# Gated recurrence scanned in PSUM in steps of 512, and a reordered front of the bidirectional scans

**Profile.** How to read it: one execution, slowest core, us unless ns; L and a number is a source line. 1 busy time by engine, 2 the same in 40 slices (tenths; PEclk the granted TensorE clock), 3 DMA queues, 4 the chain that set the end, 5 groups by cost and what they waited for, 6 DMA issues and landing times. The chain is left out here.

```text
span 3298.5 us, 29241 instructions
## 1 busy us (share of the span) xinstructions
PE 2573.4 (78%) x8955; PEld 1522.9 (46%) x8955; DVE 2360.9 (72%) x3401; ACT 1333.6 (40%) x2106; POOL 1386.7 (42%) x841
## 2 busy tenths in 40 slices
PE   1887877687787754999578978399997589768499
PEld 0333333332332322666346646377775467523365
DVE  5699798669979975555566575578886668669556
ACT  2644544264454421222243433167774257410222
POOL 1499699449969951111114334100001210024266
PEclk9899899889989886999789989599998789879799
DMA  4244155125505502556100000121210021000021
GB/s 135 41 122 109 20 130 108 29 41 122 109 20 129 109 21 56 138 137 150 33 17 10 16 0 4 36 76 60 76 57 13 3 89 52 17 13 13 11 81 64
DMA packets 86601, 203.32 MB, mean 62 GB/s; under 512 B 12816, under 2 KB 25184, under 8 KB 77920
## 3 DMA queue, kind: packets, MB, share of 16 engines
q1 hardware_dynamic: 85952, 200.63, 24.0%
q0 software_dynamic: 512, 1.05, 0.1%
HBM read 198.76 MB, written 2.88 MB: 61 GB/s over the span
## 5 line engine op out<-in xcount | busy, mean ns | idle before, releaser
L532 DVE TENSOR_TENSOR m1x_HS<-m1x_R,m1x_HS 128x512 fp32r<-128x512 f32 x256 | 175.8, 691 | 69.2 <-ACT m1x_HS L500 64.8
L493 ACT ACTIVATE m1x_R<-m1x_ph,m1s_W 128x512 f32<-128x512 f32 x256 | 176.3, 689 | 107.1 <-PE m1x_ph L308 106.3
L1337 POOL TENSOR_TENSOR t2x_KM<-t2x_KT,t2x_HM 128x2048 f32<-128x2048 f32 x8 | 28.8, 3603 | 434.8 <-ACT t2x_KT L1410 416.6
L1677 POOL TENSOR_TENSOR t3xs_QH<-t3xs_HS,t3xa_Q 128x1536 f32<-128x1536 f32 x16 | 62.0, 3877 | 352.6 <-DVE t3xs_HS L1663 352.6
L829 DVE TENSOR_TENSOR m0x_T<-m0x_S,m0x_pb 128x512 f32<-128x512 f32 x128 | 88.1, 689 | 128.3 <-PE m0x_pb L308 120.8
L2080 PE MATMUL t0x1fs_acc<-t0x1fs_HC,g_ident 128*128 128x512 f32 x256 | 134.1, 656 | 38.2 <-POOL t0x1fs_HC L2161 38.1
L2080 PE MATMUL t0x0fs_acc<-t0x0fs_HC,g_ident 128*128 128x512 f32 x256 | 135.0, 660 | 36.4 <-POOL t0x0fs_HC L2161 36.3
L815 ACT ACTIVATE m0x_S<-m0x_pa 128x512 f32<-128x512 f32 x128 | 76.6, 598 | 213.1 <-PE m0x_pa L308 213.1
L2080 PE MATMUL t0x1bs_acc<-t0x1bs_HC,g_ident 128*128 128x512 f32 x256 | 130.8, 641 | 37.1 <-POOL t0x1bs_HC L2161 37.0
L2080 PE MATMUL t0x0bs_acc<-t0x0bs_HC,g_ident 128*128 128x512 f32 x256 | 130.4, 640 | 35.8 <-POOL t0x0bs_HC L2161 35.7
L2161 POOL TENSOR_TENSOR t0x1bs_HC<-t0x1bs_HS,t0x1bs_CB 128x1024 f32<-128x1024 f32 x64 | 149.2, 2360 | 13.2 <-PE t0x1bs_acc L2080 6.6
(11 more groups left out here) (908 smaller groups left out, 7652.2 us busy)
## 6 DMA issues: line engine op xcount, KB each, us to landing
m0x_GS<-m_gate_rows SPq DMA_DIRECT2D x64, 512.0 KB, 6.6
t0x0fs_CB<-t0x0f_bc_rows SPq DMA_DIRECT2D x32, 512.0 KB, 6.1
t0x0bs_CB<-t0x0b_bc_rows SPq DMA_DIRECT2D x32, 512.0 KB, 6.4
t0x1fs_CB<-t0x1f_bc_rows SPq DMA_DIRECT2D x32, 512.0 KB, 6.3
t0x1bs_CB<-t0x1b_bc_rows SPq DMA_DIRECT2D x32, 512.0 KB, 6.8
m1x_GS<-m_gate_rows SPq DMA_DIRECT2D x16, 1024.0 KB, 4.7
m1s_W<-in_L_w SPq DMA_DIRECT2D x16, 514.0 KB, 3.3
m2x_GS<-m_gate_rows SPq DMA_DIRECT2D x8, 1024.0 KB, 4.7
```

Source lines behind the costliest of these rows:

```text
L493: a.activation(R[:, s % 4, :], ph[s % 4][:, :], ACT.Relu, bias=W[:, e % RAW, weights.cut + c:weights.cut + c + 1]).then_inc(relu_ready, 1)
L532: v.tensor_tensor(HS[:, s % 4, 1, :], R[:, s % 4, :], HS[:, s % 4, 0, :].bitcast(F32), ALU.subtract).then_inc(low_made, 1)
L1337: nc.gpsimd.tensor_tensor(KM[:, i % 2, :, :], keys, spread(HM[:, :], W), ALU.mult).then_inc(km_made, 1)
L1677: nc.gpsimd.tensor_tensor(QH[:, j % 2, 0:SPLIT], HS[:, j % 2, 0:SPLIT], Q[:, 0:SPLIT], ALU.mult).then_inc(qh_pool, 1)
```

**Starting point.**

| | us |
|---|---|
| median of 3 runs (lowest, highest) | 3297.83 (3297.12, 3304.19) |
| the profiled execution's own time | 3300.3 |
| its span | 3298.5 |
| block `t3xg`, first load issued to last memset ended | 2866.6 to 2915.1 |
| block `t3xs`, first product to the end of the last copy | 2917.6 to 3069.2 |
| four blocks `t0x..p`, for instance `t0x0bp` | 354.2 to 404.6 |

**Task.**

```
xc   = silu(causal_conv1d(x))                  # 4 taps
proj = xc @ xpw.T                              # 8 + 16 + 16 rows: dt_r, B, C
dt   = softplus(dt_r @ dpw.T + dpb)
h_t  = exp(dt * A) * h + (dt * xc) * B_t       # 16 states per channel
y_t  = sum over states of h_t * C_t, plus xc * Dskip
```

```
q = x @ Wq * 16 ** -0.5;  k = x @ Wk;  v = x @ Wv;  g = x @ Wg
gk  = log_sigmoid(x @ Wgk1 @ Wgk2 + bgk2) / 16
h_t = exp(gk_t) * h + k_t (outer) v_t          # h: 16 x 32 for each head
o_t = q_t . h_t
out = (normalised o * silu(g)) @ Wo
```

**Change tried.**

**Block `t3xg`**: the loads of the gate come first and have a semaphore of their own; the gate's path (middle rows, z, relu, abs, exp) is computed first, K and Q are projected behind it, and every ScalarE and VectorE instruction covers half of the tokens (1024), so that the halves follow each other through the engines. ScalarE's order is now: MID, MID, (relu, abs, exp) twice, K, K, ln, ln, Q, Q, exp, exp.

**Block `t3xs`**: 64 steps of one unit and one group instead of 16 units. The product with K is written back in place to the PSUM tile `pv[g]`, the scan of 512 tokens reads it there, the multiplication by Q is done by GpSimd alone, HS and QH are rings of four buffers of 512. KV is gone. On TensorE `second(s - 3)` follows `first(s)`. The code is written out without loops. The last copy is four copies of 512.

**Block `t0x..p`**: ScalarE copies the rows of group g - 1 right behind the silus of group g; TensorE's steps of time of the half dh = 1 are issued two groups behind; relu of the half dh = 0 (n = 2, 3) is done by VectorE ahead of its adds; DU of n = 0 and 2 is done by GpSimd.

```diff
@@ gated_recurrence, block t3xs
+                        def first(s):
+                            u, g, c = place(s)
+                            if g == 0:
+                                pe.wait_ge(w_loaded[u % VB], 16 * (u // VB + 1))
+                            if s >= 4:
+                                pe.wait_ge(scanned, s - 3)
+                            pe.matmul(pv[g][:, :], W[:, u % VB, 0:P], XT[:, c], start=True, stop=True).then_inc(v_made, 1)
+                        def second(s):
+                            u, g, c = place(s)
+                            pe.wait_ge(read, s + 1)
+                            pe.matmul(acc[:, g, :], W[:, u % VB, P:2 * P], QH[:, s % 4, :], start=False, stop=False,
+                                      skip_group_check=True).then_inc(summed, 1)
...
+                        for s in range(STEPS + LAG):
+                            if s < STEPS:
+                                first(s)
+                            if s >= LAG:
+                                second(s - LAG)
...
+                        def write(s):
+                            u, g, c = place(s)
+                            dve.wait_ge(v_made, s + 1)
+                            v.tensor_tensor(pv[g][:, :], K[:, c], pv[g][:, :], ALU.mult).then_inc(kv_made, 1)
+                        def scan(s):
+                            u, g, c = place(s)
+                            dve.wait_ge(kv_made, s + 1)
+                            if s >= 4:
+                                dve.wait_ge(read, s - 3)
+                            v.tensor_tensor_scan(HS[:, s % 4, :], DEC[:, c], pv[g][:, :], 0.0, ALU.mult,
+                                                 ALU.add).then_inc(scanned, 1)
+                        write(0)
+                        for s in range(STEPS):
+                            if s + 1 < STEPS:
+                                write(s + 1)
+                            scan(s)
...
+                            pool.wait_ge(scanned, s + 1)
+                            if s >= 4:
+                                pool.wait_ge(summed, s - 3)
+                            nc.gpsimd.tensor_tensor(QH[:, s % 4, :], HS[:, s % 4, :], Q[:, c], ALU.mult).then_inc(read, 1)
@@ mamba_direction, block t0x..p
+                    for n in range(2, 4):
+                        m = n % 2
+                        z = pp[0][:, 2 * m:2 * m + 2, :].rearrange("p g n -> p (g n)")
+                        dve.wait_ge(dt_made, GROUPS + 2 * m + 2)
+                        v.tensor_scalar(DT[:, 0, m * W2:(m + 1) * W2], z, V[:, 0, 5:6], 0.0, ALU.add,
+                                        ALU.max).then_inc(relu_made, 1)
...
+                    for n in (0, 2):
+                        dh = 1 - n // 2
+                        pool.wait_ge(sp_made, n + 1)
+                        nc.gpsimd.tensor_tensor(DU[:, dh, 0:W2], DT[:, dh, 0:W2], XC[:, dh, 0:W2], ALU.mult)
...
                     for g in range(GROUPS):
                         taps(g)
                         if g:
                             rows(g - 1)
+                        if g >= 2:
+                            steps_of_time(1, g - 2)
                     rows(GROUPS - 1)
```

More of the change, by code:

```diff
@@ L1524, in gated_recurrence @@
                 dec_made = sg.sem("dec_made")
-                chain = sg.sem("chain")
+                halves = [slice(h * HALF, (h + 1) * HALF) for h in range(2)]
                 with nc.Block() as block:
@@ L1542, in project @@
                             mm.then_inc(done, 1)
[L1544 to L1549, removed]
+                        pe.wait_ge(mid_loaded, 48)
+                        for h in range(2):
+                            project(pB[0:16, :], W1, XT, h, mid_made)
+                        for h in range(2):
+                            pe.wait_ge(mid_read, h + 1)
+                            project(pA, W2, MID, h, z_made)
+                        pe.wait_ge(loaded, 64)
+                        for h in range(2):
+                            project(pB, WK, XT, h, k_made)
+                        for h in range(2):
+                            pe.wait_ge(z_read, h + 1)
+                            project(pA, WQ, XT, h, q_made)
                     @block.scalar
@@ L1572, in _ @@
+                        for h, s in enumerate(halves):
+                            act.wait_ge(sp_made, h + 1)
+                            a.activation(DEC[:, s], R[:, s], ACT.Exp, scale=-1.0 / 16.0).then_inc(dec_made, 1)
                     @block.vector
@@ L1607, in _ @@
                     def _(sp):
-                        for j in range(VB):
-                            sp.dma_start(W[:, j, :], w["units"][j]).then_inc(w_loaded[j], 16)
-                        with sp.Fori(1, VI // VB) as i:
-                            for j in range(VB):
-                                sp.wait_ge(summed, i * VB + (j + (3 - VB)))
-                                sp.dma_start(W[:, j, :], w["units"][bass.ds(i * VB + j, 1)]
-                                             .rearrange("u p n -> p (u n)")).then_inc(w_loaded[j], 16)
+                        for u in range(VI):
+                            if u >= VB:
+                                sp.wait_ge(summed, GROUPS * (u - VB + 1))
+                            sp.dma_start(W[:, u % VB, :], w["units"][u]).then_inc(w_loaded[u % VB], 16)
@@ L1973, in _ @@
                                          bias=V[:, dh, 4:5]).then_inc(xc_made, 1)
[L1974 to L1977 removed]
+                        if g:
+                            copy_rows(g - 1)
+                    copy_rows(GROUPS - 1)
                     a.activation(AN[:, :, :], AN[:, :, :], ACT.Exp).then_inc(a_made, 1)
```

178 lines of the change are left out of this document (76 added, 102 removed).

**Effect.** New time over old: 0.985, so faster.

| | before | after |
|---|---|---|
| time, median (lowest to highest) | 3297.5 us (3289.4 to 3304.2) | 3244.2 us (3243.4 to 3250.2) |
| profiled execution, its span | 3300.3, 3298.5 us | 3243.4, 3241.6 us |

The ratio is 0.985, with a 95% interval of 0.983 to 0.987: faster by 53 us. Executions differ by 5 us and more in code that no kernel here changes: all that lies ahead of `t3xg`, less the four front blocks, took 2660 to 2671 us in fourteen traces. So the parts are read block by block, each between rows of its own.

What follows compares the result with a forecast made beforehand. Blocks end at barriers, each bound by its own last chain; gains of 16.0 (t3xg), 29.4 (t3xs) and 4 (front blocks) sum to 49.4 us, taking the median from 3297.8 to 3248.4 us; range 3234 to 3266.

Steps and rivals of the forecast that it cites:

- the parts' lower ends: Smallest gains forecast for the parts: t3xg 13.7 us, t3xs 23.1 us, the four front blocks -6 us.
- the tail of 3.2: In t3xs, from the last scan's end through GpSimd, TensorE and a copy of 512: 3.2 us.
- with the overlap 3.59, for two steps: 1.79 a step: In t3xs, the loop's time shared over two steps; a step taken as 1.80 us, for a gain of 29.4 us.
- the loop through GpSimd: In t3xs, from a scan through GpSimd's product and TensorE's passes back to VectorE: longest of three bounds, 1.79 us a step.
- four products with W1 are eight passes, at 0.86 each: In t3xg, W1's passes on TensorE take 6.9 us; the block's gain was forecast at 16.0 us.
- the 2 us: In the front blocks, errors start near 383.5, as before, within 2 us.
- one product of 1.23 leaves VectorE between the last two sums: At a front block's tail, one product goes from VectorE; gain taken as 1.0 us a block, 4 in all.
- The rule that I had quoted for the taps: VectorE instructions with two SBUF inputs contend with GpSimd instructions reading SBUF; a front-block tap of 0.71 took 1.03.
- Rival B: Front blocks get slower: splits stretch the taps by 1.5 to 2 us, relus hold VectorE; time 3258, chance 0.12.
- C: In t3xs, VectorE holds up GpSimd, whose product takes 2.01 for 1.28; step 2.16, time 3271, chance 0.08.
- D: Granted clock stays at 1.2 GHz in t3xs; step 3.43 us, time 3353, slower than before; chance 0.03.
- E: Nothing gained, blocks' ends hang on something no row shows, such as fetching unrolled code; time 3298, chance 0.02.

Runs made afterwards that it cites:

- e5: The changed kernel with t3xs's product with K written to a ring of four SBUF tiles, from which the scan reads it; 3292.0 us.
- e11: The changed kernel with two matmuls of 384 columns, output never read, ahead of W1's in t3xg; 3245.6 us.
- e8: The changed kernel with GpSimd's splits in the front blocks behind all four row copies and all products with XC on VectorE; 3246.4 us.
- e9: The changed kernel with the relus of both halves in the front blocks on ScalarE again; 3244.4 us.
- e10: The changed kernel with the front blocks' row copies behind all silus again and TensorE's steps of time behind the last rows; 3259.9 us.

**Why the prediction was right, and where not.**

The time, 3244.2 against 3248.4, is inside the range and inside the forecast's own. In that forecast one sum is off: by the parts' lower ends, 13.7 + 23.1 - 6 = 30.8, its slow end is 3267, not 3262; nothing here hangs on it. That the time is only 4 us off is luck in part, since misses cancel in it: `t3xs` and `t3xg` gained 7.7 more than forecast, the front blocks 4.3 less.

- **`t3xs`, right in mechanism, its term mis-sized: 33.4 for 29.4.** The first scan 0.60 behind the second product, TensorE as what the products wait for, the clock at 1.00 from 2900 on (0.50 and 0.58 in the two windows of 3 us ahead of that), and the tail of 3.2 (last scan's end 3011.0, last copy's 3014.2) are as predicted; 114.4 us stand where 118 were forecast. What was off is the step, "with the overlap 3.59, for two steps: 1.79 a step". That the loop through GpSimd is the longest bound was right by the rows. But it comes back to the same scan after three steps, the third of which costs VectorE's own 1.73, and its two steps took 3.51 (GpSimd starts 0.08 behind a scan, not 0.14, for one). That gives 5.24 for three, 1.75, and the last step is 1.13: a mean of 1.736.
- **Scans fed from PSUM free VectorE from GpSimd: shown** by `e5`, 0.7 us a step, 43.6 us in all. That is more than the block's whole gain: with the ring in SBUF the change of the block would have lost 10.
- **`t3xg`, 19.7 for 16.0.** TensorE's start, forecast 2.9 behind the first load, came at 3.0. The step that failed is "four products with W1 are eight passes, at 0.86 each", and z's the same: they took 5.79 and 3.70, not 6.9 and 6.9. I had carried the clock of the earlier trace rows, where z's passes stand behind a pause of 1.96, over to passes that follow others without one. Of the 3.7 us, 2.7 are there when the first relu starts (10.8 behind the first load, forecast 13.4); most of the rest is K's products, for whose clock I had taken the middle of two levels and which came at the full one. `e11` shows the clock on the path of the block. In eight of nine other traces z took 4.6 to 4.9; the block lasted 29.0 to 29.6 in all nine, so the gain is 19.0 to 19.7.
- **Front blocks, 4 predicted, -0.3 measured, inside its ends.** `errors` start 1.1 later in `t0x0bp`, inside the 2 us. The step that failed is "one product of 1.23 leaves VectorE between the last two sums": it left, and its neighbour took 2.34 for 1.23, so that the stretch from the first `logs` pass to the end shrank by 0.25, not by 1.2. That pass came 0.1 to 0.4 later, which took the rest. The rule that I had quoted for the taps held for this product as well, and I did not apply it there.
- **Rival B** had the mechanism of the taps (2.1 us to the last silu) but not the price: the blocks are not 1.5 us longer. **C**: GpSimd's product in `t3xs` stayed at 1.27. **D**: the clock came up in the first windows and stayed. **E**: the gains came.
- The rest, 4 us of the difference of the two spans, lies in code that the change doesn't touch.

**What to carry to other kernels.**

Look at where both inputs of each VectorE instruction lie before moving work to GpSimd: here an instruction with two SBUF inputs waited until GpSimd's instruction was over (1.92 for 1.21), one with an input in PSUM did not. Before an engine is relieved, ask what the block's last stretch starts from; here `e8` and `e9` made `errors` 0.8 and 1.8 us earlier, and the block ended no earlier for it (up to 0.3 later). And where a loop runs through several engines, count after how many steps it comes back to where it began before its length is shared out over them: the links of the forecast make 3.59 + 1.73 over three steps, 1.77 and not 1.79, with two full engines close beside it (1.71 and 1.73).

**What was not expected of the hardware.**

TensorE's granted clock fell while its passes ran without a gap. In `e10` the sixteen passes over 8 rows begin at 374.94 at a granted clock of 1.00; in the next window TensorE is busy throughout and the clock is at 0.52:

```profile
372.00:378.00 6.00, 5.17 (x12) 2.00 (x12) 0.23 (x1) 5.79 (x11) 3.42 (x5) 1.00 0.00 0
378.00:384.00 6.00, 6.00 (x9) 2.32 (x8) 2.43 (x2) 5.96 (x7) 5.50 (x8) 0.52 0.20 44
```

In the kernel before it fell beside the same passes (0.78, then 0.50 in the same two windows). In `t3xs` the passes are of 128 rows, and it stayed at 1.00 for 110 us. The rows are not the only thing that differs between the two, and z's passes, over 16 rows, ran at 1.00 for 3.6 us in the changed kernel. What made it fall, no run here tried by itself.
